# Cross attention: context columns of every first batch by transfer from a second layout

### What does this kernel compute?

```python
def _L0_xattn_ref(x1, x2, x1_2, conv_w, conv_b, bn_gamma, bn_beta):
    energy = jnp.einsum('bcn,bmn->bcm', x1, x2)
    attn = jax.nn.softmax(energy, axis=-1)
    attn = attn / (RENORM_EPS + attn.sum(axis=1, keepdims=True))
    x_r = jnp.einsum('bcm,bmn->bcn', attn, x1_2)
...
x = x + _L0_xattn_ref(_layernorm(x, axis=-1), ctx_2048, ctx_2048, ...)
```

### What was edited?

The host lays the first batch of every pair out a second time, `ctxT`, with the 512 columns on the partitions and the rows in the order in which the transposes delivered them. The kernel loads its chunks into a ring of three tiles, `cT`, and the energies of the first batch read them. The context rows of both batches are still loaded as before. TensorE transposes only for the second batch, four blocks in a step in place of eight, in alternating PSUM banks; `ctT` holds one batch. `xnT`, the columns of the normalised input, shrinks to one pair. The order of the transfers of the first pair is new, and the columns' transfers stand in the same queue as the rows'. `y`, the output of the layer, lies in `cT`.

```diff
@@ phase_a @@
-    xnT = sb("xnT", [P, KC, NP * P])
+    xnT = sb("xnT", [P, KC, P])
-    ctT = sb("ctT", [P, 4, 2, 512])
+    cT = sb("cT", [P, 3, KC, 512])
+    ctT = sb("ctT", [P, 4, 512])
...
-    y = ctT[:].rearrange("p s k n -> p (s k) n")
+    y = cT[:].rearrange("p s k n -> p (s k) n")
@@ sync @@
+            def rows(b, c):
...
+            def both(p, c):
+                if p >= 2:
+                    sp.wait_ge(s_o, 4 * (p - 2) + c + 1)
+                    sp.wait_ge(s_acc, p - 1)
+                for b in (2 * p, 2 * p + 1):
+                    rows(b, c)
+
+            def columns(p, c):
+                q = 4 * p + c
+                if q >= 3:
+                    sp.wait_ge(s_en, q - 2)
+                sp.dma_start(cT[:, q % 3, :, 0:cols(c)], w["ctxT"][p].rearrange("k n m -> n k m")[:, :, 512 * c:512 * c + cols(c)])\
+                    .then_inc(s_cT[q % 3], 16)
+
             sp.dma_start(g.X[:, 0:FIRST, :], xv[:, 0:FIRST, :]).then_inc(s_x[0], 16)
+            rows(1, 0)
+            columns(0, 0)
+            rows(0, 0)
+            sp.dma_start(g.X[:, FIRST:NP, :], xv[:, FIRST:NP, :]).then_inc(s_x[1], 16)
             for p in range(NP):
...
+                if p >= 1:
+                    both(p, 0)
+                    columns(p, 0)
+                both(p, 1)
+                columns(p, 1)
+                columns(p, 2)
+                both(p, 2)
+                both(p, 3)
+                columns(p, 3)
@@ scalar @@
-                    for h in range(2):
-                        n = 512 if j < STEPS - 1 else KC * ML
-                        act.wait_ge(s_t[h], STEPS * p + j + 1)
-                        nc.scalar.activation(ctT[:, (STEPS * p + j) % 4, h, 0:n], ring[h][:, 0:n], ACT.Copy)\
-                            .then_inc(s_tc[h], 1)
+                    n = STEPS * p + j
+                    m = 512 if j < STEPS - 1 else KC * ML
+                    act.wait_ge(s_t, n + 1)
+                    nc.scalar.activation(ctT[:, n % 4, 0:m], ring[n % 2][:, 0:m], ACT.Copy).then_inc(s_tc, 1)
@@ tensor, context_columns @@
-                for h in range(2):
-                    b = 2 * p + h
...
+                b = 2 * p + 1
...
+                if n >= 2:
+                    pe.wait_ge(s_tc, n - 1)
...
+                        last = nc.tensor.transpose(ring[n % 2][:, i * P:(i + 1) * P],
+                                                   src[:, 4 * c + i, j % 4 * P:(j % 4 + 1) * P], g.ident[:])
@@ tensor, energies @@
+                q = 4 * p + c
+                if j % 4 == 0:
+                    pe.wait_ge(s_cT[q % 3], 16 * (q // 3 + 1))
...
-                        rhs = ctT[:, n % 4, h, 0:512] if c < 3 else ctT[:, n % 4, h, k * ML:(k + 1) * ML]
+                        if h == 0:
+                            rhs = cT[:, q % 3, k, 0:cols(c)]
+                        else:
+                            rhs = ctT[:, n % 4, 0:512] if c < 3 else ctT[:, n % 4, k * ML:(k + 1) * ML]
@@ host @@
+    even = a["ctx_2048"][0::2]
+    main = even[:, 0:MF * P].reshape(NP, P, MF, D).transpose(0, 3, 2, 1).reshape(NP, D, MF * P)
+    ctxT = np.concatenate([main, even[:, MF * P:].transpose(0, 2, 1)], 2).reshape(NP, KC, P, M)
```

More of the change, by code:

```diff
@@ L333, in phase_a @@
     s_wf, s_wt = sem("wflip_psum"), sem("wtot")
-    s_t = [sem(f"ctT_psum{i}") for i in range(2)]
-    s_tc = [sem(f"ctT{i}") for i in range(2)]
+    s_t, s_tc = sem("ctT_psum"), sem("ctT")
+    s_cT = [sem(f"cT{i}") for i in range(3)]
     s_en, s_mx, s_exp, s_cws, s_a2p, s_a2 = (sem(n) for n in ("energy", "max", "exp", "cws", "a2_psum", "a2"))
@@ L374, in _ @@
             xv = w["x"].rearrange("(a b) t n -> (b t) a n", b=2)
+            def rows(b, c):
+                if c < 3:
+                    main = w["ctx"][b, 0:MF * P, :].rearrange("(p i) n -> p i n", i=MF)
+                    sp.dma_start(ctx[:, b % 4, 4 * c:4 * c + 4, :], main[:, 4 * c:4 * c + 4, :]).then_inc(s_ctx[b % 4][c], 16)
+                else:
+                    sp.dma_start(ctx[0:ML, b % 4, MF, :], w["ctx"][b, MF * P:M, :]).then_inc(s_ctx[b % 4][3], 16)
+            def both(p, c):
[4 more added lines that the diff above has]
+                    rows(b, c)
@@ L585, in columns @@
                 act.wait_ge(s_xnt, p + 1)
-                nc.scalar.activation(xnT[:, :, p * P:(p + 1) * P], ring[0][:].rearrange("p (k n) -> p k n", k=KC),
-                                     ACT.Copy).then_inc(s_xnc, 1)
+                bank = ring[(STEPS * p + (LEAD if p == 0 else 0)) % 2]
+                nc.scalar.activation(xnT[:], bank[:].rearrange("p (k n) -> p k n", k=KC), ACT.Copy).then_inc(s_xnc, 1)
                 if p == 0:
@@ L636, in normal_columns @@
                 pe.wait_ge(s_xn, p + 1)
-                pe.wait_ge(s_tc[0], STEPS * p + (LEAD if p == 0 else 0))
+                n = STEPS * p + (LEAD if p == 0 else 0)
+                pe.wait_ge(s_tc, n - 1)
                 for k in range(KC):
-                    last = nc.tensor.transpose(ring[0][:, k * P:(k + 1) * P], xt[:, p, k * P:(k + 1) * P], g.ident[:])
+                    last = nc.tensor.transpose(ring[n % 2][:, k * P:(k + 1) * P], xt[:, p, k * P:(k + 1) * P], g.ident[:])
                 last.then_inc(s_xnt, 1)
@@ L644, in context_columns @@
                 n = STEPS * p + j
-                for h in range(2):
-                    b = 2 * p + h
[L647 to L662, removed]
+                b = 2 * p + 1
+                src = ctx[:, b % 4]
+                c = j // 4
+                if j % 4 == 0:
+                    pe.wait_ge(s_ctx[b % 4][c], 16 * (b // 4 + 1))
+                if n >= 2:
+                    pe.wait_ge(s_tc, n - 1)
+                if j == (0 if p else LEAD):
+                    pe.wait_ge(s_xnc, p + 1)
+                for i in range(4):
+                    if j < STEPS - 1:
+                        last = nc.tensor.transpose(ring[n % 2][:, i * P:(i + 1) * P],
+                                                   src[:, 4 * c + i, j % 4 * P:(j % 4 + 1) * P], g.ident[:])
+                    else:
+                        last = nc.tensor.transpose(ring[n % 2][:, i * ML:(i + 1) * ML],
+                                                   src[0:ML, MF, i * P:(i + 1) * P], g.ident[0:ML, 0:ML])
+                last.then_inc(s_t, 1)
             def energies(p, j):
                 n = STEPS * p + j
-                for h in range(2):
-                    pe.wait_ge(s_tc[h], n + 1)
+                pe.wait_ge(s_tc, n + 1)
                 if j == 0:
@@ L675, in energies @@
                     for h in range(2):
-                        b = 2 * p + h
-                        rhs = ctT[:, n % 4, h, 0:512] if c < 3 else ctT[:, n % 4, h, k * ML:(k + 1) * ML]
+                        if h == 0:
+                            rhs = cT[:, q % 3, k, 0:cols(c)]
+                        else:
+                            rhs = ctT[:, n % 4, 0:512] if c < 3 else ctT[:, n % 4, k * ML:(k + 1) * ML]
                         last = nc.tensor.matmul(en[h * T:(h + 1) * T, 512 * c:512 * c + cols(c)],
-                                                xnT[:, k, b * T:(b + 1) * T], rhs, start=(k == 0), stop=(k == KC - 1))
+                                                xnT[:, k, h * T:(h + 1) * T], rhs, start=(k == 0), stop=(k == KC - 1))
                 if k == KC - 1:
@@ L2270, in layout @@
     return dict(
-        x=a["x"], ctx=a["ctx_2048"], conv_wT=a["L0_xattn_conv_w"].T, conv_b=a["L0_xattn_conv_b"],
+        x=a["x"], ctx=a["ctx_2048"], ctxT=ctxT, conv_wT=a["L0_xattn_conv_w"].T, conv_b=a["L0_xattn_conv_b"],
         bn_gamma=a["L0_xattn_bn_gamma"], bn_beta=a["L0_xattn_bn_beta"], decay=a["L1_xattn_decay"].reshape(1, 1),
```

### What did one profiled run look like?

How to read it: one execution, slowest core, us unless ns; L and a number is a source line. 1 busy time by engine, 2 the same in 40 slices (tenths; PEclk the granted TensorE clock), 3 DMA queues, 4 the chain that set the end, 5 groups by cost and what they waited for, 6 DMA issues and landing times. The chain is left out here.

```text
span 1164.9 us, 13788 instructions
## 1 busy us (share of the span) xinstructions
PE 986.4 (85%) x5039; PEld 518.4 (44%) x5039; DVE 656.5 (56%) x1235; ACT 458.2 (39%) x820; POOL 107.8 (9%) x131
## 2 busy tenths in 40 slices
PE   5899999999994879999986777637988669899994
PEld 3545545545541545555552233214554336444443
DVE  6756557547644324435434588956999945322225
ACT  3534334333322365665551787522324321111110
POOL 2000000000002000000001001450000000233320
PEclk9999999999997989999998799867999978999997
DMA  8432633543400601300002000017000015122226
GB/s 336 190 123 104 226 145 108 200 165 131 158 1 4 285 1 73 145 1 1 1 1 66 0 1 1 1 36 326 1 1 1 1 58 235 55 91 91 92 80 226
DMA packets 22611, 109.43 MB, mean 94 GB/s; under 512 B 3937, under 2 KB 4065, under 8 KB 13586
## 3 DMA queue, kind: packets, MB, share of 16 engines
q1 hardware_dynamic: 18722, 96.49, 21.7%
q0 software_dynamic: 3680, 12.06, 3.1%
q10 hardware_dynamic: 144, 0.00, 0.0%
HBM read 98.31 MB, written 10.23 MB: 93 GB/s over the span
## 5 line engine op out<-in xcount | busy, mean ns | idle before, releaser
L608 ACT ACTIVATE a_ctT<-a_ring 128x512 f32<-128x512 f32 (+1 forms) x208 | 109.8, 579 | 143.2 <-PE a_ring L657 131.2
L479 DVE SCALAR_TENSOR_TENSOR a_acc<-a_ctx,a_wcol,a_acc 128x1024 f32<-128x1024 f32 x96 | 123.3, 1285 | 3.4
L657 PEld LDWEIGHTS a_ring<-ident,a_ctx 128*128 128x128 f32 x768 | 83.4, 142 | 77.7 <-issue 43.8
L693 PE MATMUL a_out<-a_ctx,a_a 128*64 128x512 f32 (+1 forms) x416 | 108.2, 617 | 2.7 <-DVE a_a L517 2.7
L657 PE MATMUL a_ring<-ident,a_ctx 128*128 128x128 f32 x768 | 106.8, 283 | 2.8 <-ACT a_ctT L608 2.0
L678 PE MATMUL a_en<-a_ctT,a_xnT 128*64 128x512 f32 (+1 forms) x512 | 105.8, 509 | 0.8 <-ACT a_xnT L586 0.8
L2167 PE MATMUL f_a<-exp_all,exp_raw 128*128 x184 | 86.6, 594 | 1.7 <-ACT exp_raw L2083 1.7
L865 DVE TENSOR_REDUCE b_nmax<-b_sc 128x1 f32<-128x512 f32 x64 | 41.2, 686 | 64.9 <-PE b_sc L1040 64.9
L489 DVE TENSOR_REDUCE a_mxc<-a_en 128x1 f32<-128x512 f32 (+1 forms) x32 | 18.3, 573 | 68.3 <-PE a_en L678 68.2
L2089 ACT ACTIVATE f_place<-f_a 128x256 f32<-128x256 f32 x23 | 8.8, 383 | 108.3 <-PE f_a L2167 108.3
L939 ACT ACTIVATE b_wts<-b_sc,b_nmax 128x512 f32<-128x512 f32 x64 | 43.6, 691 | 19.3 <-DVE b_nmax L865 19.3
(11 more groups left out here) (383 smaller groups left out, 1696.1 us busy)
## 6 DMA issues: line engine op xcount, KB each, us to landing
a_ctx<-in_ctx SPq DMA_DIRECT2D x48, 1024.0 KB, 7.0
exp_all<-in_mr SPq DMA_DIRECT2D x8, 1536.0 KB, 16.4
b_tern_raw<-in_f SPq DMA_DIRECT2D x4, 2048.0 KB, 7.4
exp_all<-yrows SPq DMA_DIRECT2D x8, 512.0 KB, 7.5
a_ctx<-in_ctx SPq DMA_DIRECT2D x16, 130.0 KB
xrows<-exp_raw SPq DMA_DIRECT2D x8, 256.0 KB, 2.0
out<-X SPq DMA_DIRECT2D x8, 256.0 KB, 2.0
X<-in_x SPq DMA_DIRECT2D x1, 1536.0 KB, 14.2
```

What stands on the lines that cost most here:

```text
L479: ins = nc.vector.scalar_tensor_tensor(acc[rows], src, wcol[rows, i:i + 1], acc[rows], ALU.mult, ALU.add)
L608: nc.scalar.activation(ctT[:, (STEPS * p + j) % 4, h, 0:n], ring[h][:, 0:n], ACT.Copy)\
L657: last = nc.tensor.transpose(ring[h][:, i * P:(i + 1) * P], src[:, 4 * c + i, j % 4 * P:(j % 4 + 1) * P], g.ident[:])
L693: last = nc.tensor.matmul(out[h * T:(h + 1) * T, :], a2[0:rows, p % 2, i, h * T:(h + 1) * T], ctx[0:rows, (2 * p + h) % 4, i, :], start=(i ...
```

### What were the times without the change?

| | |
|---|---|
| median of 3 runs | 1167.09 us (1163.25 to 1169.31) |
| the profiled execution | 1166.67 us |
| its span in the trace | 1164.9 us |
| TensorE matmuls busy | 986.4 us (85%) |
| VectorE busy | 656.5 us (56%) |
| ScalarE busy | 458.2 us (39%) |
| transposes of the context, 128x128 | x768, busy 106.8 us, 83.4 us of weight loads |
| energy matmuls, 128x512 | x512, busy 105.8 us |
| output matmuls, 128x512 | x416, busy 108.2 us |
| ScalarE copies of the transposes | x208, busy 109.8 us |
| weighted sum on VectorE | x96, busy 123.3 us |
| HBM read | 98.31 MB |

### What did the forecast say?

TensorE was taken to bound the cross attention, busy for all 50.00 us from 100 to 150 us. 43 us in eight pairs, less 5.4 for the first pair's missing gain and 2 for its loss, gives 36 us: 1131 us, between 1120 and 1148.

### Faster or slower?

The kernel now needs 2.8% less time.

| | before | after |
|---|---|---|
| median | 1165.26 us (1163.25 to 1169.31, 4 runs) | 1133.23 us (1129.58 to 1134.12, 4 runs) |
| span of the profiled execution | 1164.9 us | 1132.4 us |
| mean granted clock of that execution | 0.937 | 0.923 |

The ratio is 0.9715, 95% interval 0.9677 to 0.9752: 32 us faster. (The four runs of before are the three of the opening and one more, hence the other median.)

A forecast was written before the change was run, and what follows sets the result against it.

The forecast's parts named there:

- The main cause: Cross attention: TensorE sets the pace, busy all 50.00 us from 100 to 150 us; shortening its work shortens the stage.
- The size of a step: Full cross attention step of 2.89 us: four transposes fewer at 0.107 us take 0.43 us off, about 5.4 us a pair.
- The traffic: Second layout adds 26.2 MB, 70 us at 374 GB/s; together 216 us in a 305 us stage, fitting the steady pairs.
- The first pair: Pair 0, DMA engines already full from 10 to 30 us: no gain counted and some 2 us of loss.
- The danger named: Column transfers in 2 KB runs at a third of the rate: transfers alone 356 us, time near 1185 us; slower: 0.04.
- 9 us more of transfer: Pair 0 needs 12 MB in place of 8.5, with the columns in front of later rows.

### Why was the prediction right?

It forecast 1131 us (1120 to 1148); the kernel takes 1133.23 us, 0.9715 of before (0.9677 to 0.9752).

**The main cause.** TensorE sets the pace of the cross attention, and in every pair it does 52 transposes less. A pair takes 36.80 us in place of 42.30, with TensorE busy all of it at full granted clock both times. With eight transposes a step put back (each of the four done twice) and all else of the change kept, a pair took 42.30 us again and the kernel 1172.99 us; with ScalarE's copies doubled to what they had been, a pair stayed at 36.80 us and the kernel at 1133.96. So it is TensorE's time, and not the copies or the banks between the two engines.

**The size of a step.** The forecast was 0.43 us a step and 5.4 us a pair, from the 0.107 us at which transposes follow each other, and not from their busy time. The step fell from 2.89 to 2.46 us, the pair by 5.50. The forecast counted seven such pairs, 37.6 us; they gave 37.2, because the last, with no transposes for a next pair, gave 4.2. Half of the group's busy time of before (106.8 us) would have promised 53 us in eight pairs; the busy time of the group fell by 41.5, because a block of four keeps the same change over from and to its neighbours as a block of eight (busy 0.66 us for 1.09).

**The traffic.** The forecast was 70 us more of transfer at the rate of the rows' transfers, to fit into the steady pairs. It took 69.5 us for 26.23 MB, 377 GB/s where the 8 KB runs had 374, and with every column transfer left out a steady pair was 36.79 us, the same as with them. The danger named, that runs of 2 KB go at a third of the rate, did not come. The Trainium skill (Perfetto Trace Analysis, DMA Optimizations) says of batching small transfers into larger ones, with 2 KB to 4 or 8 KB as its example, that it "can dramatically improve throughput"; with runs of 2 KB this trace shows no loss. It agrees with the Trainium skill (DMA: Bandwidth & Descriptors, Specifications), which puts the least transfer for the full rate at 512 B. The last chunks' columns go in runs of 260 B; these are 1.07 of the 26.23 MB, too few to show a rate of their own.

**The first pair.** The forecast was no gain and 2 us of loss; it lost 2.8 us. Here the reason was right and its picture incomplete, and how 9 us more of transfer become 2 us of loss was not worked out, so that the size came out near is partly luck. TensorE did wait for context rows, 8.1 us. But what closes pair 0 is VectorE's weighted sum: already before the change TensorE waited 1.7 us for it there, and with all column transfers left out 5.0 us. So even without these transfers pair 0 gains little from TensorE's shorter list: the sum over rows, TensorE's first work behind VectorE's, starts at 40.70 us then and started at 43.59 us before the change, and of these 2.9 us 1.7 are left at the first product of the turn (48.82 us for 50.49), as the granted clock behind the longer wait was 0.50, where it had been 1.00. The columns delay VectorE twice: the rest of X lands 2.8 us later behind a column chunk, and the energies come 3.3 us late. Leaving out three of the first pair's column transfers (2.2 MB of 26.2) brought the last pair to the same product 3.2 us earlier; leaving out all column transfers, 4.1.

**What was not forecast.** The stage ends 34.6 us earlier (36 forecast), the span is 32.5 us shorter. The missing 2.2 us lie in layers that the change does not touch: 790.3 us after, 788.1 before. At the end of the second layer the granted clock was 0.78 for 31.6 us after the change and 1.00 for the like 28.0 us before it. The earlier end of the stage does not explain it: with all column transfers left out the stage ended earliest (336.56 us) and the untouched part took 787.7 us, and with the transposes put back it ended later than before the change (380.08 us for 376.76) and the untouched part took 790.9; with the copies doubled it took 791.0, with three transfers left out 790.9. Thirteen runs of the kernel before spread from 1163.52 to 1170.64 us, so scatter of this size is common. What causes it stays open; no run isolates it.

### What carries over to other kernels?

To price instructions taken from a full engine, take the distance at which they follow each other inside a block, not their busy time or their mean duration: the ends of the block stay. Added transfers that fit on average are paid where the queue is already full, mostly at the start; there look for what closes the first unit of work on every engine (here VectorE and the input that it waits for), and at what each new transfer is put in front of. To test a price, double the instruction whose cost is disputed and leave all waits alone.

### What did the runs show of the hardware?

A stall of TensorE can cost more than its length. These stretches of the changed kernel lie right behind waits of TensorE (5.68 us for rows, 2.44 us for rows, 2.27 us for VectorE); columns: stretch, length, busy us and instructions of PE, PEld, DVE, ACT, POOL, granted clock, DMA share, GB/s.

```profile
22.95:25.90 2.95, 2.95 (x8) 1.01 (x8) 2.92 (x3) 0.78 (x2) 0.00 (x0) 0.50 1.05 387
...
33.66:36.57 2.91, 2.91 (x9) 0.97 (x9) 1.66 (x2) 0.60 (x1) 0.00 (x0) 0.52 0.96 195
46.69:49.50 2.81, 2.81 (x4) 0.42 (x4) 0.92 (x6) 1.69 (x2) 0.00 (x0) 0.63 0.98 386
```

In the first, four transposes and two energy matmuls, the clock is at its lower level, 1.2 GHz, and the step takes 2.95 us; later ones, at 2.4 GHz, take 1.6 us (27.96 to 29.55). Before the change, waits of 1.41 and 1.71 us in the same pair left the clock at 1.00.

The length of the wait does not settle it. Behind the last pair TensorE waits 2.71 us for VectorE in every kernel. The 2.9 us that follow, in the changed kernel and then in the one with ScalarE's copies doubled:

```profile
314.10:317.00 2.90, 2.90 (x8) 0.99 (x10) 0.00 (x0) 0.00 (x0) 0.00 (x0) 0.50 0.03 6
315.06:317.96 2.90, 2.90 (x14) 1.05 (x16) 0.00 (x0) 0.00 (x0) 0.00 (x0) 1.00 0.03 6
```

Before the change the clock there was 0.67. With the transposes put back, a wait of 3.14 us was followed by a clock of 1.00 (22.72 to 25.70 us) and one of 4.34 us by 0.50 (35.27 to 38.20 us). The Trainium skill (TensorE: Matmul & The Clock Gate, What's actually happening) says that "the default state is throttled, and activity releases the throttle"; these rows agree, where the clock fell, with half the clock granted right behind the stall and the full clock again while TensorE works on.

The DMA engines moved 2 KB runs at 377 GB/s and 8 KB runs at 374 GB/s, and TensorE's work of a steady pair took 36.8 us at a DMA share of 0.71 as it did at 0.48, without the column transfers.
